# Table slices split beside the scan, banks filled in passes of their own, 64 lookups scanned in place of 68

### What does this kernel compute?

```python
# B = 2048, 26 sparse fields, emb 64, hidden 128, all float32
# user_emb, item_emb: 125000 x 64; sparse_tables: 26 x 12500 x 64
ue = user_emb[user_ids]
ie = item_emb[item_ids]
se = jax.vmap(lambda t, idx: t[idx], in_axes=(0, 1), out_axes=1)(sparse_tables, sparse_features)
concat = jnp.concatenate([ue, ie, se.reshape(B, -1)], axis=-1)   # 2048 x 1792
h = jax.nn.relu(concat @ W1 + b1)
y = jax.nn.sigmoid(h @ W2 + b2)
```

### What does the change do?

The scanned lookups are now the 64 of fields 25, 24, 23 and 22; the four of field 21 are gathered. The table goes through four load buffers of one slice, and `high` and `low` have twelve buffers of one slice each in place of seven: five slices of the next table are split during tiles of the table before, two in its last tile. A split is done by halves: ScalarE writes `high`, copies half of the slice into the PSUM bank `xt_ps` (which the transposes use too), and VectorE subtracts `high` from that copy. A scanned tile fills its first bank with 14 matmuls and then its second with 14, in place of both in turn by slice. VectorE's order follows: it selects from the first bank while the second is filled, and adds up one tile later. The ring of gathered chunks has three places in place of four, the item ids are loaded from ScalarE's queue, and the last four tiles have ReLU and head one by one.

```diff
-RING = 4
+RING = 3
...
-SCANS = [(25, 16), (24, 16), (23, 16), (22, 16), (21, 4)]
+SCANS = [25, 24, 23, 22]
...
+LOADS = 4
+PARTS = 12
...
+    split_at = {}
+    for a in range(1, tables):
+        for k in range(SLICES):
+            ahead = k < PARTS - SLICES
+            split_at.setdefault((a - 1) * tiles + 5 + 2 * k if ahead else a * tiles - 1, []).append(a * SLICES + k)
+    frees = {a * tiles + tiles - 1 for a in range(tables - 1)}
...
+    split_before = {j: SLICES + sum(len(i) for m, i in split_at.items() if m <= n) for n in range(len(scan)) for j in after[n]}
...
-        table = sb("table", [P, SLICES, cols])
-        high = sb("high", [P, SLICES, cols], F32R)
-        low = sb("low", [P, SLICES, cols], F32R)
+        table = [sb(f"table{r}", [P, cols]) for r in range(LOADS)]
+        high = [sb(f"high{r}", [P, cols], F32R) for r in range(PARTS)]
+        low = [sb(f"low{r}", [P, cols], F32R) for r in range(PARTS)]
...
+        def read_place(n):
+            return {2: 3, 3: 2}.get(n, n)
...
-            for a, (f, _) in enumerate(SCANS):
-                for k in range(SLICES):
-                    if a > 0:
-
-                        sp.wait_ge(low_ready, (a - 1) * SLICES + k + 1)
-                    elif len(load_parts(k)) > 2 or load_parts(k)[1][1] < P:
-                        sp.wait_ge(tail_clear, 1)
-                    for first, end, rows in load_parts(k):
-                        sp.dma_start(table[first:end, k, :rows * emb], table_rows(f, first, end, k, rows)).then_inc(table_loaded[k], DMA_INC)
-                if a == 0:
+            for i in range(tables * SLICES):
+                if i >= LOADS:
+
+                    sp.wait_ge(low_ready, 2 * (i - LOADS) + 2)
+                elif i == LOADS - 1:
+                    sp.wait_ge(tail_clear, 1)
+                for first, end, rows in load_parts(i % SLICES):
+                    sp.dma_start(table[i % LOADS][first:end, :rows * emb], table_rows(i, first, end, rows)).then_inc(table_loaded[i % LOADS], DMA_INC)
+                if i == LOADS - 1:
...
-            def low_part(a, k):
-
-                dve.wait_ge(high_ready, a * SLICES + k + 1)
-                nc.vector.tensor_tensor(low[:, k, :], table[:, k, :], high[:, k, :], ALU.subtract).then_inc(low_ready, 1)
+            def low_part(i, h):
+
+                at = slice(h * half, (h + 1) * half)
+                dve.wait_ge(high_ready, i + 1)
+                dve.wait_ge(half_copied, 2 * i + h + 1)
+                nc.vector.tensor_tensor(low[i % PARTS][:, at], xt_ps[:, :half], high[i % PARTS][:, at], ALU.subtract).then_inc(low_ready, 1)
...
+            masks(0)
             low_part(0, 0)
-            for m in range(FIRST):
-                masks(m)
             low_part(0, 1)
-            masks(FIRST)
-            for k in range(2, SLICES):
-                low_part(0, k)
+            masks(1)
+            masks(2)
+            low_part(1, 0)
+            low_part(1, 1)
+            masks(3)
+            for i in range(2, SLICES):
+                low_part(i, 0)
+                low_part(i, 1)
...
-            for n in range(len(scan)):
-                split = n in last_of_table and n + 1 < len(scan)
-                if split:
-                    for k in range(SLICES - 1):
-                        low_part(scan[n][0] + 1, k)
+
+            for n in (0, 1):
                 select(n, 0)
                 select(n, 1)
-                if split:
-                    low_part(scan[n][0] + 1, SLICES - 1)
-                add_up(n)
-                if n == 0:
-                    masks(MASKS)
-                elif FIRST <= n and n + 2 < len(scan):
-                    masks(n + 2)
+            masks(MASKS)
+            add_up(0)
+            add_up(1)
+            select(3, 0)
+            select(3, 1)
+            masks(MASKS + 1)
+            select(2, 0)
+            select(2, 1)
+            add_up(3)
+            add_up(2)
+            for n in range(MASKS, len(scan)):
+                if n > MASKS:
+                    select(n - 1, 1)
+                    add_up(n - 1)
+                    if n + 1 < len(scan):
+                        masks(n + 1)
+                if n in frees:
+                    select(n, 0)
+                    for i in split_at[n]:
+                        low_part(i, 0)
+                        low_part(i, 1)
+                elif n in split_at:
+                    low_part(split_at[n][0], 0)
+                    select(n, 0)
+                    low_part(split_at[n][0], 1)
+                else:
+                    select(n, 0)
+            select(len(scan) - 1, 1)
+            add_up(len(scan) - 1)
...
+            act.dma_start(pair_ids[:, 1, :], item_ids.rearrange("(p t) -> p t", p=P)).then_inc(pair_loaded, DMA_INC)
...
-            def high_part(a, k):
-
-                act.wait_ge(table_loaded[k], table_in(a, k))
-                if a == 0:
-                    act.wait_ge(tail_clear, 1)
-                else:
-
-                    if k < SLICES - 1:
-                        act.wait_ge(slice_used, (a - 1) * (SLICES - 1) + k + 1)
+            def split(i, jobs_moved):
+
+                act.wait_ge(table_loaded[i % LOADS], loaded(i))
+                if i >= PARTS:
+
+                    a, k = (i - PARTS) // SLICES, (i - PARTS) % SLICES
+                    if a == i // SLICES - 1:
+                        act.wait_ge(slice_used, a * (2 * SLICES - PARTS) + k + 1)
                     else:
-                        act.wait_ge(picked_ready, 2 * max(n for n, (b, _) in enumerate(scan) if b == a - 1) + 2)
-                nc.scalar.copy(high[:, k, :], table[:, k, :]).then_inc(high_ready, 1)
+                        act.wait_ge(picked_ready, 2 * (a + 1) * tiles)
+                nc.scalar.copy(high[i % PARTS][:], table[i % LOADS][:]).then_inc(high_ready, 1)
+                if jobs_moved > 0:
+                    act.wait_ge(moved, jobs_moved)
+                for h in range(2):
+                    if i > 0 or h > 0:
+
+                        act.wait_ge(low_ready, 2 * i + h)
+                    nc.scalar.copy(xt_ps[:, :half], table[i % LOADS][:, h * half:(h + 1) * half]).then_inc(half_copied, 1)
...
+            for i in range(SLICES):
+                split(i, 0)
             for n in range(len(scan)):
-                if n in last_of_table and n + 1 < len(scan):
-                    for k in range(SLICES):
-                        high_part(scan[n][0] + 1, k)
-                for j in after[n]:
+                for j in after[n - 1] if n > 0 else []:
                     move(j)
+                for i in split_at.get(n, []):
+                    split(i, sum(len(js) for js in after[:n]))
+            for j in after[len(scan) - 1]:
+                move(j)
             for j in left:
                 move(j)
-                for q in close_order[:-1]:
-                    if relu_behind[q] == j:
-                        relu(q)
-            relu(close_order[-1])
+                for q in finish_behind[j]:
+                    relu(q * TOGETHER, TOGETHER, closes[q])
+            for first, count in finished[-TOGETHER:]:
+                relu(first, count, left[-1])
...
-            def scan_slice(n, k):
-
-                for b in range(2):
-                    if k == 0 and n >= FIRST:
-
-                        pe.wait_ge(picked_read, (2 * (n - 1) if n > FIRST else 0) + b + 1)
-                    for part in (high, low):
-                        mm = nc.tensor.matmul(banks_of(n)[b][:, :half], mask[n % MASKS][:, k, :], part[:, k, b * half:(b + 1) * half],
-                                              start=(k == 0 and part is high), stop=(k == SLICES - 1 and part is low))
-                    if k == SLICES - 1:
-                        mm.then_inc(picked_ready, 1)
-                if k < SLICES - 1 and n in last_of_table:
-                    mm.then_inc(slice_used, 1)
+            def scan_slice(n, k, b):
+
+                i = scan[n][0] * SLICES + k
+                for part in (high, low):
+                    mm = nc.tensor.matmul(banks_of(n)[b][:, :half], mask[n % MASKS][:, k, :], part[i % PARTS][:, b * half:(b + 1) * half],
+                                          start=(k == 0 and part is high), stop=(k == SLICES - 1 and part is low))
+                return mm
 
             def scan_first():
 
                 for k in range(SLICES):
-                    pe.wait_ge(low_ready, k + 1)
+                    pe.wait_ge(low_ready, 2 * k + 2)
                     for n in range(FIRST):
                         if k == 0:
                             pe.wait_ge(mask_ready, n + 1)
-                        scan_slice(n, k)
+                        for b in range(2):
+                            mm = scan_slice(n, k, b)
+                            if k == SLICES - 1:
+                                mm.then_inc(picked_ready, 1)
 
             def scan_tile(n):
                 a, t = scan[n]
                 pe.wait_ge(mask_ready, n + 1)
```

(139 more changed lines are left out.)

2 lines of the change are left out of this document (removed).

### Where does the old version spend its time?

How to read it: one execution, slowest core, us unless ns; L and a number is a source line. 1 busy time by engine, 2 the same in 40 slices (tenths; PEclk the granted TensorE clock), 3 DMA queues, 4 the chain that set the end, 5 groups by cost and what they waited for, 6 DMA issues and landing times.

```text
span 522.6 us, 6035 instructions
## 1 busy us (share of the span) xinstructions
PE 490.0 (94%) x2346; PEld 420.5 (80%) x2346; DVE 296.3 (57%) x322; ACT 68.3 (13%) x102; POOL 372.8 (71%) x385
## 2 busy tenths in 40 slices
PE   2999999998999999997999999997999999998986
PEld 2978888886888888886888888886888888887865
DVE  6585555558554455558554545567554455558540
ACT  4200000014000000013000000023000000014003
POOL 7777777777777777778777777777777777777300
PEclk9999999998999999998999999997999999998997
DMA  8973333338422333228533322339533333332200
GB/s 219 264 164 26 28 27 27 27 27 213 83 25 28 27 27 27 29 26 212 82 27 26 27 28 28 26 27 222 72 28 26 28 26 28 27 27 22 18 0 1
DMA packets 20863, 30.09 MB, mean 58 GB/s; under 512 B 8242, under 2 KB 10290, under 8 KB 20835
## 3 DMA queue, kind: packets, MB, share of 16 engines
q0 software_dynamic: 12160, 12.48, 28.6%
q1 hardware_dynamic: 8242, 16.95, 12.7%
q10 hardware_dynamic: 432, 0.29, 0.2%
HBM read 29.67 MB, written 0.01 MB: 57 GB/s over the span
## 4 chain that ended last, share of the span: by engine, by line
PE 84%; DVE 10%; issue 3%; DMA 1%; ACT 1%; SPq 0%; DVEq 0%; ACTq 0%
PE pick_ps L446 68%; PE h_ps L496 9%; DVE picked L308 4%; DVE low L287 4%; PE xt_ps L485 4%; PE h_ps L446 2%; DVE mask L296 1%; DMA table<-L_rec_sparse_tables_dram 1%; PE spread_ps L521 1%; PE spread_ps L436 1%; ACT xt L399 0%; ACT high L391 0%; ACT relu_h L404 0%; SPq L237 0%; SPq L228 0%
## 5 line engine op out<-in xcount | busy, mean ns | idle before, releaser
L251 POOL DMA_INDIRECT x<-L_rec_sparse_tables_dram,field_rows x320 | 308.4, 964 | 97.5 <-issue 97.2
L446 PE MATMUL pick_ps<-high,mask 128*128 128x448 f32 x924 | 349.7, 378 | 20.1 <-DVE picked L308 17.6
L446 PE MATMUL pick_ps<-low,mask 128*128 128x448 f32 x924 | 342.5, 371 | 0.0
L308 DVE TENSOR_TENSOR picked<-pick_ps,one_hot 128x448 f32<-128x448 f32 x132 | 112.4, 926 | 205.0 <-PE pick_ps L446 205.0
L446 PEld LDWEIGHTS pick_ps<-high,mask 128*128 128x128 f32 x924 | 176.9, 191 | 42.5 <-issue 23.0
L446 PEld LDWEIGHTS pick_ps<-low,mask 128*128 128x128 f32 x924 | 177.1, 192 | 13.3
L399 ACT COPY xt<-xt_ps 128x512 f32<-128x512 f32 (+1 forms) x59 | 33.3, 564 | 431.1 <-PE xt_ps L485 431.1
L316 DVE TENSOR_REDUCE x_kept<-picked 128x64 f32<-128x896 f32 x68 | 73.8, 1085 | 2.2
L296 DVE TENSOR_TENSOR mask<-spread_ps,held 128x896 fp32r<-128x896 f32 x68 | 73.3, 1080 | 0.0
L496 PE MATMUL h_ps<-xt,w 128*128 128x512 f32 (+1 forms) x118 | 61.5, 604 | 2.3 <-ACT xt L399 2.1
L485 PEld LDWEIGHTS xt_ps<-eye,x 128*128 128x128 f32 x176 | 21.9, 140 | 22.7 <-issue 22.7
(11 more groups left out here) (32 smaller groups left out, 55.3 us busy)
## 6 DMA issues: line engine op xcount, KB each, us to landing
table<-L_rec_sparse_tables_dram SPq DMA_DIRECT2D x35, 392.0 KB, 5.8
x<-L_rec_sparse_tables_dram,field_rows POOLq DMA_INDIRECT x320, 3.3
table<-L_rec_sparse_tables_dram SPq DMA_DIRECT2D x20, 52.5 KB, 8.4
w<-in_L_rec_W_dram SPq DMA_DIRECT2D x1, 896.0 KB, 12.7
table<-L_rec_sparse_tables_dram SPq DMA_DIRECT2D x15, 56.0 KB, 5.5
x_kept<-L_rec_sparse_tables_dram,field_rows POOLq DMA_INDIRECT x28, 3.4
x<-in_L_rec_user_emb_dram,pair_rows POOLq DMA_INDIRECT x16, 7.1
x<-in_L_rec_item_emb_dram,pair_rows POOLq DMA_INDIRECT x16, 7.1
```

The source lines that it names most:

```text
L251: nc.gpsimd.indirect_dma_start(out=to, out_offset=None, in_=source, in_offset=bass.IndirectOffsetOnAxis(ap=rows, axis=0), element_offset=o ...
L308: nc.vector.tensor_tensor(picked[n % 2][:, :, s].rearrange("p e s -> p s e"), banks_of(n)[k][:, :half].rearrange("p (s e) -> p s e", e=emb ...
L446: mm = nc.tensor.matmul(banks_of(n)[b][:, :half], mask[n % MASKS][:, k, :], part[:, k, b * half:(b + 1) * half], start=(k == 0 and part is ...
```

### How long did it take before?

| what | value |
|---|---|
| median of 3 runs | 521.95 us (521.77 to 525.03) |
| the profiled execution: its own time, its span | 524.34 us, 522.6 us |
| PE busy | 490.0 us (94%), 2346 matmuls |
| DVE busy | 296.3 us (57%) |
| ACT busy | 68.3 us (13%) |
| POOL busy | 372.8 us (71%) |
| granted TensorE clock, mean | 0.977 |
| a gather from a sparse table, median from issue to landing | 3.3 us |
| PE idle ahead of the scan's matmuls, ended by VectorE's read of a bank | 17.6 us, 15 times |
| chain that ended last | PE 84%, DVE 10%, issue 3%, DMA 1%, ACT 1% |

### What happened to the run time?

Run time went down by 5.3%.

The changed kernel takes 494.89 us (494.0 to 496.12, 4 runs) where the one before takes 521.86 us: a ratio of 0.9472, 95% interval 0.9429 to 0.9515. The profiled execution took 496.12 us, with a span of 494.0 us; its granted TensorE clock was 0.970 in the mean.

The account below looks back on a forecast made before the run. TensorE bounds the kernel before, GpSimd's 384 gathers after: last gather starts at 486 us, lands about 3 later, transpose 0.4, last move to end about 5.5, giving 495 us, 80% range 489 to 503; TensorE alone would end near 475.

Parts of the forecast that it names:

- TensorE alone would end near 475 us: TensorE's end without the gathers' limit: 522 - 24 - 15 - 12 + 4 = 475 us.
- A change of table: Scan, four changes of table: splits moved beside earlier tiles save about 4 us at each, 15 in all.
- The 12 us for passes and an earlier first select: TensorE's scan: passes by bank and the earlier select of the first tile together save 12 us.
- The first three tiles: Start of the scan: splitting the first table through one PSUM bank by halves costs perhaps 4 us.
- The last gather would start at 486 us: GpSimd's row of 384 gathers: 4.4 + 383 x 1.25 + 2.5 = 486 us.
- 1.6 us of delay were left where 2.5 were put: Gathers delayed by VectorE's subtractions: of 11 us, 2 or 3 stay at the start; 2.5 in the sum.
- From the last gather to the end 9 us: Kernel's end: landing about 3 us, transpose 0.4, last move to end about 5.5; total 495 us.
- The way to the other side, the one PSUM bank holding the scan near 525 us: ScalarE-VectorE chain through one PSUM bank holds turns and scan; scan stays last, near 525 us; slower 0.03.

### Why was the prediction right?

The forecast was 495 us by way of a change of bottleneck, from TensorE to GpSimd, and 494.89 us was measured. The main cause: four lookups, one table and most of the waits went off TensorE, so that GpSimd's row of 384 gathers, now hardly delayed by VectorE, sets the end. That is shown: eight gathers more made the kernel 9.8 us slower (504.69 us), while a scan that ended 5.4 us later changed nothing (494.17 us).

Step by step:

- *TensorE alone would end near 475 us.* Near enough. In two variants of the changed kernel in which TensorE was last, the span ended 20 to 21 us behind the last scan matmul; with the scan's last matmul at 456.8 us that is 477 to 478, some 16 us ahead of the measured span. As device time, some 2 us more, it is 4 to 5 us above the forecast. The terms were less exact. A change of table cost 4 to 5 us over an ordinary tile's 7.08 (11.3, 11.0, 12.0, 11.0 us), 17 in all where 15 were put. But the forecast took all of it off, and three changes remain: their tiles take 7.7 to 9.6 us where a tile without a job takes 5.8, so some 7.6 us of the 17 are still paid. The 12 us for passes and an earlier first select were a guess, and no run prices them alone. The first three tiles ended 3.3 us later than before, where 4 were put.
- *The last gather would start at 486 us.* It started at 484.09: the first gather came 0.76 us earlier, and 1.6 us of delay were left where 2.5 were put, most of it at one gather under the one-hot. The delay's cause is shown: with VectorE's operand put back in SBUF and all else kept, the kernel took 500.93 us, 6.0 us more, and gathers under a subtraction took up to 1.36 us in place of 0.94.
- *From the last gather to the end 9 us.* It took 9.9: 3.7 to the transpose where about 3 were put, 0.5 to the move, and 5.7 from the last move to the end where 5.5 were put. Of the 3.7, 3.3 are the landing; then TensorE was still at work on the tiles before, at the lower clock. The sum was a time on the profile's scale; the device time is 2.1 us above the span (496.12 against 494.0), which the sum left out. A gather 1.9 us earlier, a tail 0.9 us longer and these 2.1 us make 496.1, which is the profiled execution; the median of the four lies 1.2 us below it. So the mechanism and the terms to some 2 us were right, and the hit to 0.1 us is luck.
- *The way to the other side, the one PSUM bank holding the scan near 525 us.* It didn't come, but it was a real danger: with all seven slices split in the last tile the kernel took 521.25 us, since a slice takes 2.6 us through the bank and TensorE waited 30.6 us for the low parts, where it is 3.3 in the changed kernel.

Where the 27 us came from, by three runs. The kernel before with nothing but the 64 lookups takes 504.52 us, 17.3 less. The whole change with only VectorE's operand put back in SBUF takes 500.93 us, 3.6 less again: its last gather starts 4.7 us sooner than with the 64 lookups alone, 1.0 of it from an earlier first gather and the rest from less delay, as halves with gaps between them hold fewer gathers. The operand in PSUM gives the last 6.0.

What the passes by bank and the splits beside the scan are for is seen when they are undone: without the passes the kernel takes 511.03 us, and without the early splits 521.25, because either puts TensorE last again. They keep TensorE ahead of the gathers now that a split goes through one PSUM bank: split in the last tile, each change of table took 13 to 14 us more than in the changed kernel. What they gain without the PSUM operand is not shown. With the 64 lookups alone the last scan matmul stands at 473.05 us; 20 to 21 us behind it, as where TensorE waits for no gather, is 493 to 494 us, where that kernel's span was 503.0. So by this estimate TensorE was not what kept that kernel from the changed one's time, but undelayed gathers without the passes and splits were not tried. The passes pay at the changes of table, in tiles without a job (5.77 us against 6.92) and in tiles behind a split (7.08 against 7.5), and nothing in the other tiles with a job. How much of their 16 us is due to VectorE's order, which stayed as the passes need it, was not separated. The smaller parts of the change (three places in the ring, the item ids from ScalarE's queue, the last four heads one by one) were not tried by themselves.

### What carries over to other kernels?

Before summing what a change saves on the busiest engine, add up the row of work that runs beside it and the piece behind its last step: here that gave the time, and the savings on TensorE beyond it were only slack. Slack is still needed: parts that seem to be worth nothing at the end can each be what keeps the old bottleneck below the new one. Don't read the slack off the waits: TensorE waited 9.3 us for gathers, but by itself it would have ended some 16 us sooner than it did, since behind a wait it also ran at the lower clock. And look at what the place of one engine's operands does to another engine: one input of VectorE moved from SBUF to PSUM made the kernel 6 us faster by way of GpSimd's gathers.

### What did the runs show of the hardware?

- A VectorE subtraction with both inputs in SBUF holds a gather that GpSimd starts while it runs, until about the end of that subtraction. In the kernel before, with subtractions of 1.08 us end to end, held gathers took mostly 1.70 us in place of 0.95; with halves of 0.62 us and gaps, the worst took 1.36 and most were not held. The one-hot, which also has two SBUF inputs, held a gather for 1.80 us. With one input in PSUM 35 gathers started while a subtraction ran, and none took more than 0.95 us. The Trainium skill, page "SBUF — State Buffer", section "Who interferes with whom", says that a VectorE instruction with two SBUF inputs contends with a GpSimd instruction that reads SBUF, and that one with at most one SBUF input, outside the 2-port perf modes, does not contend with GpSimd. The trace agrees, with 1.36 against 0.95 us for the operand's place alone. The delay is felt only at the gather's start (0.40 us when the subtraction begins 0.07 us ahead of the gather, none when it begins 0.07 us behind); that the gather reads its row numbers just then would fit, and was not tried.
- The place of that input didn't change VectorE's own time: a half of 448 elements has a median of 624 ns from PSUM and from SBUF alike.
- Waits of TensorE cost twice. In the stretch with 30 us around a change at which it waited for the split, the granted clock fell to 0.74 of the full 2.4 GHz in the mean. In the changed kernel it fell at 468 us, behind a wait of 2.75 us for a gather, to 0.5, which is the 1.2 GHz level, and stayed there to the end. At that level the eight matmuls of one head took 1.71 us in the changed kernel, where the same eight had taken 0.95 in the kernel before, and TensorE has three such heads between the gather that starts at 474.08 and the last one's transpose:

```profile
478.36 1.71 PE L573 MATMUL spread_ps<-w_col,relu_h 128*128 128x1 f32 x8
```

```profile
513.76 0.95 PE L521 MATMUL spread_ps<-w_col,relu_h 128*128 128x1 f32 x8
```
